# Value product whole, once per step, and the order of the score blocks around it

## The diff under test

The value product is issued over all 512 columns at once, after the third score block of a step, instead of in two halves of 256 columns. The three score blocks come first, then both maximum blocks of a pair, the product, the fourth score block and the other pair. Banks are taken in the order of their numbers.

```diff
@@ of_step
-        yield ("ST", g, 0)
-        yield from cut[0][0:1]
-        yield ("ST", g, 1)
-        yield from cut[0][1:2]
+        for i in range(3):
+            yield ("ST", g, i)
+        yield from cut[0]
         yield from [x for x in first + second if x[0] == "M"]
         if g >= PV_LAG:
-            yield ("PV", g - PV_LAG, 0)
-        yield ("ST", g, 2)
-        yield from cut[1][0:1]
+            yield ("PV", g - PV_LAG)
         yield ("ST", g, 3)
-        yield from cut[1][1:2]
-        if g >= PV_LAG:
-            yield ("PV", g - PV_LAG, 1)
+        yield from cut[1]
@@
-    BANKS = (0, 4, 1, 5, 2, 6, 3)
+    BANKS = (0, 1, 2, 3, 4, 5, 6)
@@ pv
-                cols = slice(part * QC // 2, (part + 1) * QC // 2)
                 for i in range(4):
-                    last = nc.tensor.matmul(banks[7][32 * i:32 * i + VW, cols], v_all[:, p, kt, i // 2, :], probs[:, g % 4, i, cols],
-                                            start=(kt == 0 and part == 0), stop=(kt == TPB - 1 and part == 1), tile_position=(0, 32 * i))
-                if part:
-                    last.then_inc(s_pv, 1)
+                    last = nc.tensor.matmul(banks[7][32 * i:32 * i + VW, :], v_all[:, p, kt, i // 2, :], probs[:, g % 4, i, :],
+                                            start=(kt == 0), stop=(kt == TPB - 1), tile_position=(0, 32 * i))
+                last.then_inc(s_pv, 1)
```

More of the change, by code:

```diff
@@ L257, in of_step @@
         cut = [[x for x in m if x[0] == "S"] for m in (first, second)]
-        yield ("ST", g, 0)
-        yield from cut[0][0:1]
-        yield ("ST", g, 1)
-        yield from cut[0][1:2]
+        for i in range(3):
+            yield ("ST", g, i)
+        yield from cut[0]
         yield from [x for x in first + second if x[0] == "M"]
         if g >= PV_LAG:
-            yield ("PV", g - PV_LAG, 0)
-        yield ("ST", g, 2)
-        yield from cut[1][0:1]
+            yield ("PV", g - PV_LAG)
         yield ("ST", g, 3)
-        yield from cut[1][1:2]
-        if g >= PV_LAG:
-            yield ("PV", g - PV_LAG, 1)
+        yield from cut[1]
     def closing():
         for g in range(N_STEP - PV_LAG, N_STEP):
-            for part in range(2):
-                yield ("PV", g, part)
+            yield ("PV", g)
     def attention():
@@ L736, in pv @@
             def pv(event):
-                _, g, part = event
+                _, g = event
                 p, s = divmod(g, STEPS)
                 half, kt = divmod(g, TPB)
[L740 to L746, removed]
-                cols = slice(part * QC // 2, (part + 1) * QC // 2)
+                if g == 0:
+                    pe.wait_ge(s_ones, 1)
+                if kt == 0 and half:
+                    pe.wait_ge(s_pve, half)
+                pe.wait_ge(s_aread, a_turn["ST", g, 3] + 1)
                 for i in range(4):
-                    last = nc.tensor.matmul(banks[7][32 * i:32 * i + VW, cols], v_all[:, p, kt, i // 2, :], probs[:, g % 4, i, cols],
-                                            start=(kt == 0 and part == 0), stop=(kt == TPB - 1 and part == 1), tile_position=(0, 32 * i))
-                if part:
-                    last.then_inc(s_pv, 1)
+                    last = nc.tensor.matmul(banks[7][32 * i:32 * i + VW, :], v_all[:, p, kt, i // 2, :], probs[:, g % 4, i, :],
+                                            start=(kt == 0), stop=(kt == TPB - 1), tile_position=(0, 32 * i))
+                last.then_inc(s_pv, 1)
             for event in front_events():
```

## The computation

```python
def L0(x):                                   # x: 2 x 2048 x 256, f32
    q, k, v = proj(wq, bq), proj(wk, bk), proj(wv, bv)   # 16 heads of 16
    q = q * cos + rotate_half(q) * sin
    k = k * cos + rotate_half(k) * sin
    scores = einsum('bhqd,bhkd->bhqk', q, k) / sqrt(16)
    attn = softmax(scores, axis=-1)
    out = einsum('bhqk,bhkd->bhqd', attn, v)
    return out @ wo.T + bo
x = layernorm(x + L0(x))
# then top 3 of 12 experts per token, weighted:
#   gelu(x @ Wup[e] + bup[e]) @ Wdown[e] + bdown[e],  256 -> 1024 -> 256
x = layernorm(x + experts(x))
```

## The kernel as it stood

| | |
|---|---|
| three timed runs | 2509.84, 2510.5, 2520.3 us |
| profiled execution: time, span | 2499.28 us, 2497.5 us |
| mean granted TensorE clock | 0.922 of full speed |
| busy: PE, DVE, ACT, POOL | 91%, 85%, 71%, 18% |
| chain that ended last: PE, DVE | 55%, 33% |
| L974, exponentials (ACT) | 2048, 1112.3 us |
| L1098, maxima of two banks at once (DVE) | 883, 1071.0 us |
| L733, score blocks (PE) | 2048, 781.3 us |
| L711, maximum blocks (PE) | 2048, 775.2 us |
| L749, value products (PE) | 8192 records, 685.2 us |

### Its profile

How to read it: one execution, slowest core, us unless ns; L and a number is a source line. 1 busy time by engine, 2 the same in 40 slices (tenths; PEclk the granted TensorE clock), 3 DMA queues, 4 the chain that set the end, 5 groups by cost and what they waited for, 6 DMA issues and landing times.

```text
span 2497.5 us, 52107 instructions
## 1 busy us (share of the span) xinstructions
PE 2265.3 (91%) x18912; PEld 1342.6 (54%) x18912; DVE 2120.3 (85%) x3295; ACT 1774.9 (71%) x3423; POOL 446.4 (18%) x314
## 2 busy tenths in 40 slices
PE   7779999999999899999999998753999999999992
PEld 4333333333333333333333333643999999999992
DVE  5679999889999989999789982763898898988995
ACT  2148888668888768887578887113878888788871
POOL 6540000000000000000210000373222222222222
PEclk9889999789999979998689999655999999999996
DMA  7331122022102222220211200246445554555325
GB/s 245 92 99 24 19 35 32 6 32 35 32 11 36 31 73 36 32 36 6 31 20 22 34 8 14 83 143 200 121 121 141 170 128 121 137 133 164 59 50 149
DMA packets 111086, 185.01 MB, mean 74 GB/s; under 512 B 24272, under 2 KB 83792, under 8 KB 101712
## 3 DMA queue, kind: packets, MB, share of 16 engines
q1 hardware_dynamic: 88848, 153.35, 23.9%
q0 software_dynamic: 21888, 28.72, 6.1%
q10 hardware_dynamic: 192, 0.79, 0.2%
HBM read 191.72 MB, written 58.17 MB: 100 GB/s over the span
## 4 chain that ended last, share of the span: by engine, by line
PE 55%; DVE 33%; POOL 4%; issue 3%; ACT 2%; DMA 2%; SPq 0%; POOLq 0%; ACTq 0%; DVEq 0%
DVE mpart L1098 24%; PE ring L876 14%; PE ring L733 12%; PE pv_bank L749 11%; PE ring L857 7%; PE pv_bank L857 7%; POOL slots L629 3%; DVE mpart L1101 2%; DVE mpart L1102 2%; DVE den L1089 2%; PE ring L842 1%; PE ring L658 1%; ACT part L959 1%; ACT probs L974 1%; DVE products L1057 1%
## 5 line engine op out<-in xcount | busy, mean ns | idle before, releaser
L974 ACT ACTIVATE probs<-ring 128x512 f32<-128x512 f32 x2048 | 1112.3, 595 | 270.3 <-PE ring L733 154.3
L1098 DVE TENSOR_REDUCE mpart<-ring 128x2 f32<-128x1024 f32 x883 | 1071.0, 1222 | 99.8 <-PE ring L711 96.2
L733 PE MATMUL ring<-kq 50*128 50x512 f32 x2048 | 781.3, 462 | 46.2 <-DVE mpart L1098 24.9
L711 PE MATMUL ring<-kq 48*128 48x512 f32 x2048 | 775.2, 465 | 15.4 <-DMA kq<-turned 10.8
L749 PE MATMUL pv_bank<-probs,v_all 128*32 128x256 f32 x8192 | 685.2, 408 | 6.0 <-ACT part L959 5.9
L733 PEld LDWEIGHTS ring<-kq 50*128 50x128 f32 x2048 | 316.8, 193 | 499.9 <-DVE mpart L1098 309.1
L876 PE MATMUL ring<-x_r,w_r 128*128 128x256 f32 x2880 | 403.1, 287 | 5.9 <-DVE w_r L1256 4.4
L876 PEld LDWEIGHTS ring<-x_r,w_r 128*128 128x128 f32 x2880 | 370.5, 194 | 6.5 <-issue 4.6
L749 PEld LDWEIGHTS pv_bank<-probs,v_all 128*32 128x32 f32 x8192 | 164.5, 110 | 388.6 <-issue 221.8
L1018 ACT ACTIVATE arena<-ring,bup_sb 128x256 f32<-128x256 f32 x480 | 247.2, 515 | 132.4 <-PE ring L876 130.3
L711 PEld LDWEIGHTS ring<-kq 48*128 48x128 f32 x2048 | 315.6, 194 | 35.4 <-DVE mpart L1098 18.6
(11 more groups left out here) (141 smaller groups left out, 1537.6 us busy)
## 6 DMA issues: line engine op xcount, KB each, us to landing
v_all<-w_exp SPq DMA_DIRECT2D x120, 1024.0 KB
kq<-turned SPq DMA_DIRECT2D x186, 128.0 KB, 6.0
turned<-stage SPq DMA_DIRECT2D x32, 512.0 KB, 3.7
arena<-slots SPq DMA_DIRECT2D x60, 264.0 KB, 3.1
bdn_sb<-b_exp SPq DMA_DIRECT2D x60, 128.0 KB, 2.1
arena<-x_t SPq DMA_DIRECT2D x8, 512.0 KB, 8.9
attn<-part SPq DMA_DIRECT2D x128, 32.0 KB, 2.3
den<-part SPq DMA_DIRECT2D x128, 32.0 KB, 2.5
```

The lines of the kernel that those rows point to most:

```text
L711: last = nc.tensor.matmul(dst, kq[rows, p % 2, 0, q_at:q_at + P], kq[rows, p % 2, 1, k_at:k_at + QC], start=True, stop=True)
L733: nc.tensor.matmul(dst, kq[rows, p % 2, 1, kt * P:(kt + 1) * P], kq[rows, p % 2, 0, q_at:q_at + QC], start=True, stop=True).then_inc(s_afu ...
L974: nc.scalar.activation(probs[:, g % 4, i, :], bank, ACT.Exp, scale=float(1.0 / np.sqrt(HD))).then_inc(s_aread, 1)
L1098: nc.vector.tensor_reduce(two, ring[:, low:high + 1, :], X, ALU.max).then_inc(s_wread, 1)
```

## Timing with the edit

Slower: a run takes 1.1% more time than it did.

| | before | changed |
|---|---|---|
| median, four runs each | 2510.17 us (2502.03 to 2520.3) | 2536.96 us (2532.3 to 2550.37) |
| ratio, 95% interval | 1 | 1.0113 [1.0057, 1.0169] |
| profiled execution, span | 2497.5 us | 2530.5 us |
| mean granted clock | 0.922 | 0.935 |
| first to last exponential | 159.8 to 1546.9 us | 156.2 to 1579.8 us |

The account below looks back on a forecast made before the run. TensorE was taken to bound attention at 2.46 us per step; +0.46 for turns less 0.34 for change-overs gave +0.12, taken as +0.08, and 512 x 0.08 = 41 us led to 2550 us, range 2485 to 2640.

Parts of the forecast that it names:

- What was expected of the step: Attention step on TensorE: 2.46 us, plus 0.46 for added turns, less 0.34 for change-overs, makes 2.58 us.
- The 0.34: TensorE, per attention step: one change-over out of the value product (0.19 us) and one into it (0.15, estimated) saved.
- The 0.46: TensorE, per attention step: six turns of blocks instead of four, two more of 0.23 us each.
- The step that failed: TensorE in attention: the new order adds 0.46 us of turns, the whole product saves 0.34, net +0.12 per step.
- 0.08 us per step: Attention: likeliest added cost, below the summed +0.12; over 512 steps 41 us.
- hand-overs between halves: Attention: they bind part of the stretch, 2.74 us per step over 800 us, not 2.46; a reason for taking +0.08.
- The other side: Change-overs cost more than read, TensorE's step falls under ScalarE's 2.38 us, 36 us won, 2475 us; chance of faster 0.22.

## Review

### Why the prediction was right, and where its reason failed

The time forecast was 2550 us, 2485 to 2640, slower; measured were 2536.96. Point by point:

- **What was expected of the step.** The sum was 2.46 us of TensorE work, less 0.34 for one change-over into and out of the product, plus 0.46 for two blocks that no longer run beside another: 2.58 us. The trace shows 2.60, but not for this reason. The 0.34 held (the whole product takes 0.99 us where two halves took 2 x 0.58, and its way out, 0.42, is paid once). The 0.46 did not: with the new order and the product in halves, in a run that was at half clock and bound by TensorE throughout, the step was 4.75 us against 4.32 in the half-clock stretches of the kernel before, one turn of 512 columns more (0.43 there, 0.23 at full clock), not two. In the trace of the changed kernel two score blocks start together at 1011.85 us and the next at 1012.08; blocks on one row half start 0.23 us or more apart in this trace, so the two are the first and the third of the step, and the third, on the free half, goes ahead of the second: five turns, not six. So TensorE's own work fell, to some 2.35 us (an estimate: 2.46 - 0.34 + 0.23). With the exponential cut to half of its columns, 97 of 400 plain steps of the changed kernel indeed took 2.42 us or less.
- **The step that failed: the order was named as the cause, and the whole product as a saving.** With the whole product alone, in the old order where every score block has its partner, the kernel took 2545.48 us, as slow as the full change. The main cause of the slowdown is the whole product, because of the ring through the PSUM banks that it closes: product 0.99 us, 0.54 until the exponential of the first score block behind it starts, exponential and hand-over 0.65, 0.42 for the maximum block that takes over the bank, then the next product. These make 2.60 us, and no step can be shorter while all four stand. With the exponential cut from 0.60 to 0.38 us, the whole product in the old order fell to 2468.83 us, by 77. That the prediction's sum came to nearly the same number as the ring is luck, as is the part of the forecast time that rests on it.
- **What was not looked at: the waits over the turn of the banks.** A product in halves has the ring too, but with the same terms it would be 0.58 + 0.54 + 0.65 + 0.42 = 2.19 us, an estimate, under the 2.46 of TensorE's work; in the profile before no maximum block waits for an exponential. The prediction counted TensorE's time as if every block could start as soon as TensorE was free. The Trainium skill ("Perfetto Trace Analysis", Matmuls) says that independent matmul groups should rotate through different PSUM banks so that the evacuation of one overlaps the next group's matmuls, and that larger matmuls are more efficient when possible. The product agrees with the second (0.99 against 1.16 us); for the first, eight blocks that rotate over seven banks still left a maximum block waiting for an exponential, 24.3 us in 82 steps.
- **From the step to the kernel.** The prediction took 0.08 us per step, 41 us, shaded down from its own sum by guess. One reason it gave, hand-overs between halves that make 2.74 us of the step instead of 2.46, was mostly the clock: in 220 us at full clock the kernel before took 2.53 per step. There the count of exponentials, 348 before and 328 after, gives 0.15 us a step, 79 us in 512 steps. The kernel lost 27. The clock is where the trace shows the largest part come back: in the three windows with VectorE's reciprocals it was granted 0.82, 0.84 and 0.77 before and 0.87, 0.89 and 0.91 after, and attention had 174.5 us at half clock before and 111.9 after. With those reciprocals cut to 32 columns in both kernels, two runs at the same mean clock (0.947) took 2425.98 and 2487.07 us, 61 apart. Two misses that partly cancel, too small a cost per step and no gain from the clock, brought the forecast within 13 us. Why the clock came back sooner after the change no run tells, nor where the other 18 us went.
- **The other side.** The fear was that change-overs cost more than read, so that TensorE's step would fall under ScalarE's 2.38 us and the kernel gain 36 us. The first half came true in substance: TensorE's own work did fall, as above (and in the old order to 2.10 us, an estimate: 0.99 + 0.42 + 3 x 0.23). Nothing was gained, since the ring does not contain that work.

### What to carry to other kernels

Before a long operation is put whole into an engine's queue, follow the buffers around it: long operation, first fill behind it, its read, and the refill of that buffer ahead of the next long operation; if this sum is over the step, the engine's own savings do not show (here both orders tried took 2.60 us), and splitting the long operation can be worth more than the change-overs it costs (in the old order 2510.17 us split against 2545.48 whole). A bound is not shown because a sum of busy times meets the measured step: shorten something that only one of the two explanations contains (here the exponential) and see which moves, and look at the shortest steps as well as at the usual one, as they show what the busy engine can do. A cost per step should be taken over stretches of one clock, and the stretches at the other clock counted by themselves.

### What was not expected of the hardware

With the new order and the product in halves, TensorE was busy for 2411.28 of 2415 us of attention and yet held at 0.50 of its clock (1.2 GHz) all the time; the kernel took 3543.12 us. The Trainium skill ("TensorE: Matmul & The Clock Gate", What's actually happening) says that the default is throttled and that activity releases the throttle; here a stage that was busy in the records from end to end did not release it. The stretch at half clock began at 149.1 us and lasted 2440.5; the kernel before and the changed one have such a stretch at the same place (from 150.0 and 145.3 us), which ended after 20.5 and 27.3 us. It is one run, and what in this sequence of instructions held the clock down was not tried.
